# Order of the scores within the attention ticks of TensorE

**Profile.** How to read it: one execution, slowest core, us unless ns; L and a number is a source line. 1 busy time by engine, 2 the same in 40 slices (tenths; PEclk the granted TensorE clock), 3 DMA queues, 4 the chain that set the end, 5 groups by cost and what they waited for, 6 DMA issues and landing times.

```text
span 407.8 us, 6942 instructions
## 1 busy us (share of the span) xinstructions
PE 379.6 (93%) x2274; PEld 329.9 (81%) x2274; DVE 298.3 (73%) x604; ACT 223.0 (55%) x447; POOL 183.5 (45%) x207
## 2 busy tenths in 40 slices
PE   6798999999989898699999999999999999999995
PEld 6687889999889797578788878888788888888885
DVE  5689688798688866777677767676877666666664
ACT  4789876567755545455645454444453444545440
POOL 5978443613662113655434245543354353544410
PEclk9999999999999999999999999999999999999999
DMA  5911111110000100222222221222332343323101
GB/s 128 311 32 53 49 21 41 51 45 2 0 10 20 20 6 2 78 79 79 79 77 57 74 80 39 78 79 83 94 94 80 114 131 90 105 82 112 40 0 51
DMA packets 20818, 27.16 MB, mean 67 GB/s; under 512 B 10928, under 2 KB 13616, under 8 KB 20784
## 3 DMA queue, kind: packets, MB, share of 16 engines
q1 hardware_dynamic: 20784, 26.73, 22.8%
HBM read 24.36 MB, written 1.05 MB: 62 GB/s over the span
## 4 chain that ended last, share of the span: by engine, by line
PE 53%; DVE 3%; issue 2%; POOL 1%; ACT 1%; DVEq 0%; ACTq 0%; POOLq 0%
PE bank L1344 15%; PE bank L1346 15%; PE bank L1345 15%; PE bank L1241 1%; PE bank L1264 1%; PE bank L1222 1%; PE bank L1202 1%; PE bank L1463 1%; POOL wl L586 1%; PE bank L1433 1%; DVE t_t L1036 1%; DVE h_t L1053 1%; DVE t_t L1029 1%; PE bank L1428 1%; DVE hl L1058 0%
## 5 line engine op out<-in xcount | busy, mean ns | idle before, releaser
L586 POOL TENSOR_TENSOR wl<-wraw,wh 128x768 fp32r<-128x768 f32 x48 | 88.9, 1851 | 102.3 <-DVE hl L1058 102.3
L1344 PE MATMUL bank<-xh,wh 128*128 128x512 f32 (+1 forms) x280 | 105.5, 377 | 2.5 <-DVE t_t L1029 2.3
L1346 PE MATMUL bank<-xh,wl 128*128 128x512 f32 (+1 forms) x280 | 99.9, 357 | 0.0
L1345 PE MATMUL bank<-xl,wh 128*128 128x512 f32 (+1 forms) x280 | 99.8, 357 | 0.0
L687 ACT ACTIVATE hh<-h_t 128x512 fp32r<-128x512 f32 (+1 forms) x72 | 40.3, 559 | 90.5 <-DVE h_t L1053 79.4
L1058 DVE TENSOR_TENSOR hl<-h_t,hh 128x512 fp32r<-128x512 f32 (+1 forms) x72 | 45.6, 633 | 24.7 <-ACT hh L687 24.5
L1029 DVE SCALAR_TENSOR_TENSOR t_t<-s_t,bank 128x512 f32<-128x512 f32 (+1 forms) x72 | 42.9, 596 | 24.8 <-ACT s_t L831 24.5
L1344 PEld LDWEIGHTS bank<-xh,wh 128*128 128x128 f32 x280 | 52.8, 189 | 10.0 <-issue 2.8
L1346 PEld LDWEIGHTS bank<-xh,wl 128*128 128x128 f32 x280 | 52.7, 188 | 7.9
L1345 PEld LDWEIGHTS bank<-xl,wh 128*128 128x128 f32 x280 | 52.9, 189 | 6.8
L1344 PE MATMUL bank<-hh,wh 128*128 128x512 f32 (+1 forms) x140 | 50.0, 357 | 2.1 <-DVE hl L1058 2.0
(11 more groups left out here) (121 smaller groups left out, 579.8 us busy)
## 6 DMA issues: line engine op xcount, KB each, us to landing
wraw<-w SPq DMA_DIRECT2D x54, 384.0 KB, 3.1
kbd<-khl SPq DMA_DIRECT2D x80, 8.0 KB
out<-x SPq DMA_DIRECT2D x8, 128.0 KB, 2.4
kbd<-khl SPq DMA_DIRECT2D x40, 16.0 KB
x<-x_in SPq DMA_DIRECT2D x2, 256.0 KB, 3.7
ctx_v<-ctx_in SPq DMA_DIRECT2D x2, 256.0 KB, 6.5
x<-x_in SPq DMA_DIRECT2D x1, 512.0 KB, 5.8
ot<-sel_in SPq DMA_DIRECT2D x1, 512.0 KB, 5.3
```

Source lines behind the costliest of these rows:

```text
L586: ops.tensor_tensor(wl[:, slot, :], src, wh[:, slot, :].bitcast(F32), ALU.subtract).then_inc(F.w_split, 1)
L1344: nc.tensor.matmul(o, wh[:, slot, w_sl], rh, start=first, stop=False, skip_group_check=reopened)
L1345: nc.tensor.matmul(o, wh[:, slot, w_sl], rl, start=False, stop=False, skip_group_check=reopened)
L1346: return nc.tensor.matmul(o, wl[:, slot, w_sl], rh, start=False, stop=stop, skip_group_check=reopened)
```

**Starting point.**

| what | us |
|---|---|
| median of 3 runs (lowest to highest) | 410.05 (409.54 to 410.12) |
| profiled execution, span from first to last instruction | 407.8 |
| TensorE (PE) busy | 379.6 (93%) |
| VectorE (DVE) busy | 298.3 (73%) |
| ScalarE (ACT) busy | 223.0 (55%) |
| GpSimd (POOL) busy | 183.5 (45%) |

**Reference program.**

```python
x = x + tanh(g_xattn[0]) * L0_xattn(layernorm(x), ctx, ctx)     # 32 query heads, 8 kv heads, D = 8
x = x + tanh(g_ffn[0])   * L0_ffn(layernorm(x), ...)            # down(silu(gate) * up), int weights
x = x + tanh(g_xattn[1]) * L1_xattn(layernorm(x), ctx, ctx, Wc, bc)  # 16 query heads, 4 groups, then @ Wc.T + bc
x = x + tanh(g_ffn[1])   * L1_ffn(layernorm(x), ...)            # router, top 8 of 32 experts, inner 96

# attention
scores = einsum('bkgsd,bktd->bkgst', qh, kh) * scale
out = einsum('bkgst,bktd->bkgsd', softmax(scores), vh)
```

**Change tried.** In the list of TensorE, `scores(a, n + 1)` is issued at the head of the tick: in layer 0 ahead of the transposes of the queries and of `xm`, in layer 1 behind the logits but ahead of the transposes of queries, `yt` and `xm` and ahead of the projection. No other engine's list is changed.

```diff
             def tick0(n):
                 a, (t, u) = A[0], divmod(n, 4)
+                if n + 1 < a.total:
+                    scores(a, n + 1)
                 if u == 2 and t + 1 < TT:
                     q_transposes(a, t + 1)
                 if u == 1 and 0 <= t - 2 < TT:
                     x_transposes(a, t - 2)
-                if n + 1 < a.total:
-                    scores(a, n + 1)
                 if 0 <= n - 2 < a.total:
                     values(a, n - 2)
...
             def tick1(h, i):
                 a, (t, u), t0, n = A[1], divmod(i, 2), h * HT, h * HT * 2 + i
+                for b in due("logits", h, i):
+                    logits(b)
+                if i + 1 < 2 * HT:
+                    scores(a, n + 1)
                 if u == 0 and t + 1 < HT:
                     q_transposes(a, t0 + t + 1)
-                for b in due("logits", h, i):
-                    logits(b)
                 for b in due("project", h, i):
                     project(b)
                 if h == 1:
                     for b in due("y", h, i):
                         y_transposes(b)
                 for b in due("turn", h, i):
                     x_transposes(a, b)
-                if i + 1 < 2 * HT:
-                    scores(a, n + 1)
                 if 0 <= i - 2 < 2 * HT:
                     values(a, n - 2)
```

**Effect.** About level: a run takes 0.37% more time than it did.

| | before | after |
|---|---|---|
| median of 5 runs each (lowest to highest), us | 410.05 (409.54 to 410.13) | 411.49 (410.36 to 411.90) |
| profiled execution, us | not listed | 411.90 |
| its span, us | 407.8 | 409.7 |
| its mean granted TensorE clock | 1.000 | 0.992 |
| TensorE busy, us | 379.6 | 381.9 |

The ratio is 1.0037, 95% interval 1.0025 to 1.0049: the change made the kernel slower by 1.4 us, where 0.9 us faster was forecast. The profiled execution of after is the slowest of its five. TensorE does the same instructions (2274 in both profiles), yet its busy time rose by 2.3 us. That points to instructions that ran slower.

What follows compares the result with a forecast made beforehand. The prediction took TensorE to bound the kernel where the ticks lie. Gains of 0.56 and 0.57 us less 0.46 us gave 0.67 us, plus a few tenths: 410.05 - 0.9 = 409.1 us, range 407.9 to 410.9.

Steps and rivals of the forecast that it cites:

- TensorE has almost no idle time beside the feed-forward matmuls: Stretches beside feed-forward matmuls: TensorE busy 39.32 of 40 us from 60 to 100, so almost no idle time to fill.
- Two waits for the feed-forward input `xm`: First 15 ticks, layer 0: scores run while transposes of xm wait for ScalarE, filling 0.56 and 0.57 us.
- The projection's tick in layer 1: Layer 1 tick with a projection: scores ahead of it make TensorE wait until 133.39, not 132.93, about 0.46 us lost.
- Few layer 1 ticks have the form: Layer 1: few ticks resemble the projection's; second-half ones lie a feed-forward step apart, no wait expected; no further loss priced.
- The sum: Whole kernel: 0.56 + 0.57 - 0.46 = 0.67 us gained, plus a few tenths passed down the chain; 0.9 us taken off.
- The way to the other side: Several layer 1 ticks stall on the subtraction, 0.46 us or more each; query transposes late for ScalarE: about 411.2 us; slower by over 0.2%: 0.18.

**Why the prediction was wrong.**

The prediction was a gain of 0.9 us, to 409.1 us. The kernel went to 411.49 us, outside the range of 407.9 to 410.9. The main cause: in the first tick of layer 1, the four query transposes moved out of TensorE's wait for VectorE's subtraction. The idle stretch grew from 1.62 to 2.06 us. Behind it, in the trace of the changed kernel, the granted clock was 0.50 in place of 1.00 (1.2 in place of 2.4 GHz) from 117.2 to 120.6 us. TensorE lost 1.86 us right there, and at their ends the two traces are 1.95 us apart. In the executions without a trace the fall is inferred from their times and mean clocks.

Point by point:

- *TensorE has almost no idle time beside the feed-forward matmuls, so nothing is to be won there.* Right where it was read: from 60 to 100 us TensorE is busy 39.33 of 40 us after, 39.32 before. But from 100 to 150 us, where the first tick of layer 1 stands between feed-forward matmuls, it was busy only 44.77 of 50 us before, and the idle share was read only as a limit on gains. Idle time that a move can lengthen was not looked for.
- *Two waits for the feed-forward input `xm`, 0.56 and 0.57 us, are filled by the scores, a gain of 1.13 us.* The mechanism was right, its worth was not: both waits are gone, and with layer 0's ticks changed alone the kernel took 410.06 us against 410.13. Behind the first one a gain of 0.22 us at 33.43 us (33.65 before) had shrunk to 0.07 us at 36.65 us (36.72 before). Behind the second one TensorE's next transposes waited 0.72 us for ScalarE's exponential, where it had been 0.25, and started at 43.78 as against 43.85 us. At 47.65 us the scores waited 0.32 us for the transfer of the keys and started where they had before, at 47.66. The transfers are issued one after another by SyncE, whose list stood at the same time in both traces (46.49 and 46.48 us). Where TensorE, VectorE and ScalarE are all nearly full, a filled wait was handed to the next.
- *The projection's tick in layer 1 loses 0.46 us.* Missed: the wait there grew from 0.26 to 0.86 us, but the next wait on a subtraction shrank from 1.05 to 0.48 us. The net was 0: TensorE was 1.82 us behind at the transposes ahead of the projection (133.46 against 131.64 us) and 1.83 us behind it (140.13 against 138.30 us).
- *Few layer 1 ticks have the form in which the scores, put first, wait longer for the subtraction.* This is the step that failed: the forecast priced the projection's tick alone. The form to look for was not the projection but any work that stood between two scores on the one bank of layer 1. The first tick of layer 1, at 115 us, had the query transposes there, with 1.62 us of idle time still behind them, the longest wait for a subtraction in the trace. The move could only lengthen that wait, and its own price was small. The same tick alone in the new order, in an execution whose clock held, lost 0.23 us.
- *The sum holds no term for the clock.* This failed with it, and it is the larger part. The clock was 1.000 throughout the trace of before, and it was taken as given. The kernel with only this one tick changed took 410.25 to 410.28 us in three executions at a mean clock of 0.993 or 0.994, and 411.24 to 412.02 us in eight at 0.989 to 0.991. The two medians, 410.28 and 411.87, differ by 1.6 us. With four unused transposes put back into the wait of the changed kernel it took 410.12 us, 1.37 us less. Up to 0.5 us of that may come from a VectorE instruction that was shorter in its trace, 0.40 in place of 0.98 us. So the main cause of the loss is the clock: where it falls it costs about 1.6 us, and the order itself costs 0.2 us in this tick.
- *The way to the other side: stalls on the subtraction in several ticks, and late query transposes, 411.2 us.* The time came near, the reason did not. With all ticks in the new order but the first of layer 1 the kernel took 410.34 us, ratio 1.0005 (0.9997 to 1.0014), and the kernel with the four unused transposes kept the query transposes late and took 410.12 us. One tick, not several, made most of the loss, and that the time lies near 411.2 us is luck.

By the Trainium skill, "TensorE: Matmul & The Clock Gate", Part 1, the clock has two levels, full and half rate, as long as no more than two cores of a die are busy. The rows agree: 0.50 from 117.2 to 120.6 us, 1.00 before and after it. It also says that the number of matmuls at half rate, before the clock rises to full, varies between runs of one kernel. For a fall of the clock the traces show something like it: behind the same idle 2.06 us it fell in the trace of the changed kernel and held in that of the kernel with only this tick changed.

**What to carry to other kernels.**

Work that stands inside a wait of TensorE costs no time, and it keeps the idle stretch short. Before an instruction is moved ahead of others, look for the longest wait in front of it; if what it jumps over stood in that wait, the move lengthens it, and the price can be the clock of the next microseconds (here 1.6 us) rather than that of the late instructions (here 0.2 us). A filled gap is a gain only if the next wait in the chain does not take it.

**What the runs showed of the hardware.**

- The clock fell after 2.06 us of idle time that followed full use (TensorE busy 4.00 of 4 us from 110 to 114), in the one profiled execution of the changed kernel. By their times it fell in 4 of its 5 executions and in 8 of 11 of the kernel with one tick changed, whose profiled execution shows the same idle stretch with the clock at 1.00. The kernel before, with 1.62 us, had 2 of 34 executions above 411 us, at a mean clock of 0.987. No profile of those two exists, so where their clock fell is open.
- A fall of the clock is not always paid for. In the changed kernel it fell a second time near 168 us, behind an idle 1.81 us that the kernel before has too. The traces of three other kernels (all ticks but the first of layer 1, that first tick alone, and the one with the four unused transposes) show a fall there too, near the end of the same idle 1.81 us. In the changed kernel the clock was 0.50 from 169 to 171 us, but the work there waits for VectorE's routing anyway, and the distance between the traces stayed the same: 1.83 us ahead of it and 1.81 us behind it. The wait for the router's weights shows where it went. These rows of the timeline are of before, then of after:

```profile
166.82 0.39 PE L1344 MATMUL bank<-hh,wh 128*128 128x256 f32 x1 [1.81 <-DVE hl L1058]
...
172.70 0.47 PE L1463 MATMUL bank<-wts,sel 128*128 128x512 f32 x1 [0.95 <-DVE wts L1114]
176.23 0.66 PE L1407 MATMUL bank<-ident,ot 128*128 128x128 f32 x4 [0.97 <-ACT ot L687]
```

```profile
168.65 0.58 PE L1344 MATMUL bank<-hh,wh 128*128 128x256 f32 x1 [1.81 <-DVE hl L1058]
...
174.50 0.47 PE L1463 MATMUL bank<-wts,sel 128*128 128x512 f32 x1 [0.23 <-DVE wts L1114]
178.04 0.66 PE L1407 MATMUL bank<-ident,ot 128*128 128x128 f32 x4 [0.96 <-ACT ot L687]
```

The wait of 0.95 us became 0.23 us, and the half-rate matmuls used up the rest. So the mean granted clock of an execution does not tell its time: apart from those two, the kernel before ran at mean clocks of 0.989 to 1.000 with times from 409.53 to 410.55 us, and the two executions at 0.989 took 409.85 and 409.81 us.
